# Two half-token FFNs around linear attention: token halves shifted by one, with the second half's last six down products and its norm placed after the first half's

**Trace summary.** One profiled execution on the slowest core, in us unless ns is written; L12 is line 12 of the kernel. 1 busy time (PEld: TensorE's weight loads), 2 busy tenths in 40 slices (PEclk: granted clock), 3 DMA queues, 4 the chain that ended last, 5 costly groups with the idle time before them and its releaser, 6 DMA issues.

```text
span 125.3 us, 2365 instructions; the slowest of 8 cores (123.9 to 125.3 us)
## 1 busy us (share of the span) xinstructions
PE 116.8 (93%) x860; PEld 106.4 (85%) x860; DVE 85.5 (68%) x180; ACT 66.6 (53%) x124; POOL 44.5 (36%) x54
## 2 busy tenths in 40 slices
PE   5999999999999999998998996998899999999991
PEld 5889899999899999998987895675589888898990
DVE  0667899869786696658886999999377762440451
ACT  4466882596744864684675789805045323232320
POOL 4010000472516433444597367979000043033200
PEclk9999999999999999999999999999999999999999
DMA  3999997764688327992000000000000000000001
GB/s 90 198 256 265 318 326 191 186 173 160 165 285 240 103 59 203 260 347 98 5 0 0 0 0 5 3 0 3 0 0 0 5 0 0 0 0 0 5 0 42
DMA packets 4187, 12.50 MB, mean 100 GB/s; under 512 B 592, under 2 KB 1232, under 8 KB 4048
## 3 DMA queue, kind: packets, MB, share of 16 engines
q1 hardware_dynamic: 3888, 12.19, 33.8%
q10 hardware_dynamic: 288, 0.16, 0.4%
HBM read 12.22 MB, written 0.13 MB: 99 GB/s over the span
## 4 chain that ended last, share of the span: by engine, by line
PE 33%; issue 19%; DVE 15%; POOL 14%; DMA 8%; ACT 7%; SPq 1%; POOLq 0%; DVEq 0%
POOL sil L427 12%; DMA raw<-in_w 8%; PE G L1201 5%; PE U L1201 5%; PE Y L1136 4%; PE Y L1138 3%; PE Y L1137 3%; DVE w_lo L782 3%; PE G L1205 2%; PE U L1205 2%; DVE raw L1037 2%; PE T L1217 2%; ACT L506 2%; DVE turned_sb L833 2%; DVE stats L743 1%
## 5 line engine op out<-in xcount | busy, mean ns | idle before, releaser
L427 POOL TENSOR_TENSOR sil<-sil,cb 128x512 f32<-128x512 f32 (+1 forms) x11 | 16.6, 1517 | 37.2 <-ACT sil L561 22.2
L782 DVE TENSOR_TENSOR w_lo<-raw,w_hi 128x1024 fp32r<-128x1024 f32 (+2 forms) x21 | 22.9, 1102 | 0.9 <-ACT w_hi L553 0.8
L1136 PE MATMUL Y<-w_hi,turned_sb 128*128 128x256 f32 x75 | 21.9, 291 | 0.9 <-DVE w_lo L782 0.4
L1137 PE MATMUL Y<-w_hi,turned_sb 128*128 128x256 f32 x75 | 20.9, 279 | 0.0
L1138 PE MATMUL Y<-w_lo,turned_sb 128*128 128x256 f32 x75 | 20.9, 278 | 0.0
L553 ACT CAST w_hi<-raw 128x1024 fp32r<-128x1024 f32 (+2 forms) x20 | 19.1, 973 | 2.8 <-DMA raw<-in_w 2.8
L578 ACT CAST turned_sb<-T 128x512 fp32r<-128x512 f32 (+2 forms) x21 | 11.3, 539 | 10.5 <-PE T L1217 8.3
L1136 PEld LDWEIGHTS Y<-w_hi,turned_sb 128*128 128x128 f32 x75 | 14.1, 188 | 1.9 <-DVE turned_sb L833 1.0
L803 DVE TENSOR_TENSOR T<-sil,U 128x512 f32<-128x512 f32 (+1 forms) x14 | 8.9, 637 | 10.0 <-POOL sil L427 9.8
L427 POOL TENSOR_TENSOR sil<-sil,comb 128x512 f32<-128x512 f32 (+1 forms) x5 | 5.4, 1076 | 25.9 <-ACT sil L564 25.9
L561 ACT ACTIVATE sil<-G 128x512 f32<-128x512 f32 (+1 forms) x14 | 7.8, 555 | 12.7 <-PE G L1138 12.6
(11 more groups left out here) (203 smaller groups left out, 271.6 us busy)
## 6 DMA issues: line engine op xcount, KB each, us to landing
raw<-in_w SPq DMA_DIRECT2D x15, 512.0 KB, 5.1
aw<-in_aw SPq DMA_DIRECT2D x1, 1280.0 KB, 10.0
raw<-in_w SPq DMA_DIRECT2D x3, 384.0 KB, 7.1
raw<-in_w SPq DMA_DIRECT2D x3, 256.0 KB, 3.7
cst<-in_consts SPq DMA_DIRECT2D x1, 514.5 KB, 6.8
x<-in_x ACTq DMA_DIRECT2D x1, 128.0 KB, 3.4
x<-in_x SPq DMA_DIRECT2D x1, 128.0 KB, 3.2
power_t<-in_decay_rows SPq DMA_DIRECT2D x1, 128.0 KB, 6.7
```

What stands on the lines that cost most here:

```text
L427: nc.gpsimd.tensor_tensor(by, by, weight, ALU.mult).then_inc(scaled_done, 1)
L782: nc.vector.tensor_tensor(piece(w_lo, i), raw[:, i % RAW, 0:n], piece(w_hi, i).bitcast(F32), ALU.subtract).then_inc(lo_done, 1)
L1136: nc.tensor.matmul(out, m_h, w_h, start=first, stop=False)
L1137: nc.tensor.matmul(out, m_l, w_h, start=False, stop=False)
```

**Timings so far.**

| what | value |
|---|---|
| time, median of 3 runs | 127.26 us |
| profiled execution, its own time | 127.42 us |
| span of its slowest core | 125.3 us (8 cores: 123.9 to 125.3) |
| PE / PEld busy | 116.8 / 106.4 us |
| DVE / ACT / POOL busy | 85.5 / 66.6 / 44.5 us |
| chain that ended last | PE 33%, issue 19%, DVE 15%, POOL 14%, DMA 8%, ACT 7% |

**Computes.**

```python
x = x + 0.5 * ffn(layernorm(x))
x = x + attn(layernorm(x))
x = x + 0.5 * ffn(layernorm(x))

def attn(x):                       # 4 sequences x 256 tokens x 256 channels, 16 heads of 16
    xx = concat([x[:, 1:2], x[:, :-1]]) - x          # the token before, minus this one
    r, k, v = (x + xx*tm_r) @ Wr.T, (x + xx*tm_k) @ Wk.T, (x + xx*tm_v) @ Wv.T
    g = sigmoid((x + xx*tm_g) @ Wg.T)
    # per head, token after token: o = r (S + u k v^T);  S = w S + k v^T
    o = wkv_scan(r, k, v, exp(-exp(time_decay)), time_first)
    return layernorm(o*g @ Wo.T) * ln_w + ln_b
def ffn(h):                        # 16 routed experts of 176, top 6 of 2 groups of 4; 2 shared
    return sum_e comb[:, e] * (silu(h Ge.T) * (h Ue.T)) @ De.T + shared(h)
```

**Modification.** The host hands each core its halves shifted by one: OWN now begins with the token ahead of the core's own first and ends one short of its last; that last token is PRE's last row. So v and k of rows 0 to 126 need no PRE token. The last four steps' downs (six tiles) are done for OWN alone, and their PRE halves follow after the last step's. OWN is added, normed, transposed and projected to v and k first; PRE's transposes stand between the v and the k projection. The last token's k and v are eight one-column products behind the g projection. The copies that make the spreading matrices move from the FFN's steps to the attention, as do the own rows of x, now fetched by two transfers. The order of gates, ups and table loads at the first FFN's end stays.

```diff
+LATE_DOWN = STEPS_1 - 4
+IT_SLOT = [s % TR for s in range(LATE_DOWN)] + [TR, 0, TR + 1, 1] + [s % TR for s in range(STEPS_1, STEPS)]
...
@@ sync
+            sp.wait_ge(ffn_added, 1)
+            sp.wait_ge(lo_done, PIECES)
+            sp.dma_start(x_own[0:P - 1, :], x[1:P, OWN, :]).then_inc(x_moved, 16)
+            sp.wait_ge(ffn_added, 2)
+            sp.dma_start(x_own[P - 1:P, :], x[P - 1:P, PRE, :]).then_inc(x_moved, 16)
...
@@ gpsimd, ahead of the loop that multiplies the state by r
+            pool.wait_ge(ha_first, 1)
+            pool.wait_ge(xm_done, K)
+            nc.gpsimd.tensor_tensor(xx[:, :, SEQ - 1:SEQ], ha[:, :, SEQ - 1:SEQ], ha[:, :, SEQ:SEQ + 1],
+                                    ALU.subtract).then_inc(xx_last_done, 1)
             pool.wait_ge(ha_pre, 1)
...
             nc.gpsimd.tensor_tensor(xm["v"][:, :, 0:P], xm["v"][:, :, 0:P], ha[:, :, 1:P + 1],
                                     ALU.add).then_inc(xm_pre_done, 1)
+            pool.wait_ge(xx_last_done, 1)
+            for i, m in enumerate("kv"):
+                nc.gpsimd.tensor_tensor(last_mix[:, i], xx[:, :, SEQ - 1], par(f"tm_{m}"), ALU.mult).then_inc(last_mixed, 1)
+            pool.wait_ge(last_mixed, 2)
+            for i in range(2):
+                nc.gpsimd.tensor_tensor(last_mix[:, i], last_mix[:, i], ha[:, :, SEQ], ALU.add).then_inc(last_mixed, 1)
             pool.wait_ge(r_out, 1)
...
@@ scalar
-                if SPREAD_AT <= s < SPREAD_AT + 3:
-                    spread_matrices(s - SPREAD_AT)
...
             norm_root(N_A0)
-            norm_root(N_A1)
-            spread_matrices(3)
             wait_all_split(act)
             act.wait_ge(h_turned, 3)
-            nc.scalar.copy(ha[:, :, P + 1:SEQ + 1], by_k(half(T[0], 0))).then_inc(ha_done, 1)
-            act.wait_ge(h_turned, 4)
...
+            nc.scalar.copy(ha[:, :, P:SEQ], by_k(half(T[0], 0))).then_inc(ha_done, 1)
+            norm_root(N_A1)
+            spread_matrices(0)
...
+            act.wait_ge(v_mm, 1)
+            nc.scalar.copy(v_hi[:, :, 1:P], by_k(half(U[0], 0))[:, :, 0:P - 1]).then_inc(v_hi_done, 1)
+            act.wait_ge(h_turned, 4)
+            nc.scalar.copy(ha[:, :, 0::SEQ], by_k(half(T[1], 0))[:, :, 1::P - 2]).then_inc(ha_first, 1)
+            nc.scalar.copy(ha[:, :, 1:P], by_k(half(T[1], 0))[:, :, 0:P - 1]).then_inc(ha_pre, 1)
+            act.wait_ge(k_mm, 1)
+            nc.scalar.copy(ks[:, :, 1:P], by_k(half(U[1], 0))[:, :, 0:P - 1]).then_inc(k_out, 1)
+            act.wait_ge(v_lo_done, 1)
+            nc.scalar.copy(v_t[:, :, 0:P - 1], by_k(half(U[0], 0))[:, :, 0:P - 1]).then_inc(v_out, 1)
             act.wait_ge(xx_pre_done, 1)
             scale_prefix("k")
...
-            scale_prefix("v")
             act.wait_ge(r_mm, 1)
             nc.scalar.copy(r_t[:], by_k(half(T[1], 0))).then_inc(r_out, 1)
+            spread_matrices(1)
+            scale_prefix("v")
             load_table(6, ACT.Exp)
             token_powers()
             act.wait_ge(xx_done, 1)
+            act.wait_ge(xx_last_done, 1)
             for k in range(K):
                 nc.scalar.activation(xm["g"][:, k, :], xx[:, k, P:SEQ], ACT.Copy,
                                      scale=par("tm_g", k)).then_inc(g_scaled, 1)
...
             channel_powers()
+            spread_matrices(2)
...
@@ vector
+            add_ffn(OWN, STEPS_1 - 1, x[:, OWN, :])
+            dve.wait_ge(ffn_added, 1)
+            norm_stats(N_A0, x[:, OWN, :])
+            norm_tokens(OWN)
+            add_ffn(PRE, STEPS_1 - 1, x[:, PRE, :])
+            dve.wait_ge(ffn_added, 2)
+            norm_stats(N_A1, x[:, PRE, :])
...
             v_low()
-            prep_weights()
+            mix_r()
             dve.wait_ge(dt_done, K)
             dve.wait_ge(k_out, 1)
             outer(0)
             scan(0, 0, UB)
+            prep_weights(1)
+            prep_mean_of_scaled()
             outer(1)
...
@@ tensor
+                halves = (OWN,) if s >= LATE_DOWN else range(passes)
                 for n, tile in enumerate(tiles):
...
+                    for t in halves:
+                        mm = down_half(s, n, tile, t, at)
                 mm.then_inc(down_done, 1)
...
+            def late_downs():
+                for s in range(LATE_DOWN, STEPS_1):
+                    for n, tile in enumerate(PAIRS[s]):
+                        mm = down_half(s, n, tile, PRE, SEQ)
+                mm.then_inc(pre_down_done, 1)
...
             def own_project(m, bank, done):
...
+                if m == "g":
+                    pe.wait_ge(last_mixed, 4)
+                    for i, of in enumerate("kv"):
+                        for c in range(K):
+                            for kk in range(K):
+                                mm = nc.tensor.matmul(bank[:, C + i * K + c:C + i * K + c + 1],
+                                                      aw[:, MIX.index(of), kk, c * P:(c + 1) * P],
+                                                      last_mix[:, i, kk:kk + 1], start=(kk == 0), stop=(kk == K - 1))
                 mm.then_inc(done, 1)
...
-            keep_clock(G[1], ident, WARM_NORM)
-            for t in (OWN, PRE):
-                turn_h(N_A0 + t, t, T[t], lambda bank, k: bank[:, k * P:(k + 1) * P])
+            late_downs()
+            turn_h(N_A0, OWN, T[0], lambda bank, k: bank[:, k * P:(k + 1) * P])
             keep_clock(G[1], ident, WARM_MIX)
             pe.wait_ge(aw_loaded, 16)
             pe.wait_ge(ha_done, 1)
             own_values_project(U[0], v_mm)
+            turn_h(N_A1, PRE, T[1], lambda bank, k: bank[:, k * P:(k + 1) * P])
             pe.wait_ge(xm_done, K)
             own_project("k", U[1], k_mm)
-            pe.wait_ge(spread_done, 4)
             pe.wait_ge(v_hi_done, 1)
             pe.wait_ge(v_lo_done, 1)
             spread_v(0)
+            spread_v(1)
             pe.wait_ge(xm_done, 2 * K)
             pe.wait_ge(ha_pre, 1)
             own_project("r", T[1], r_mm)
-            spread_v(1)
```

More of the change, by code:

```diff
@@ L169, in piece @@
             return part[:, off:off + n]
-        raw = sb("raw", [P, RAW, WIDE * K])
-        flat = raw[:].rearrange("p r w -> p (r w)")
+        raw_all = sb("raw_all", [P, RAW * WIDE * K + 8])
+        flat = raw_all[:]
+        raw = flat[:, 0:RAW * WIDE * K].rearrange("p (r w) -> p r w", r=RAW)
         at = [0]
@@ L177, in in_raw @@
             at[0] += n
[L178 removed]
+            assert at[0] <= RAW * WIDE * K + 8
             part = flat[:, at[0] - n:at[0]]
@@ L204, in macaron, with it_part, slot_free @@
         turned_sb = sb("turned_sb", [P, 2, TR, WIDE], F32R)
-        it_hi, it_lo = turned_sb[:, 0], turned_sb[:, 1]
-        spread_sb = sb("spread_sb", [P, 3 * D // 4, P], F32R)
-        spread_parts = [spread_sb[:, i * D // 4:(i + 1) * D // 4] for i in range(3)]
+        spread_sb = sb("spread_sb", [P, 3 * D // 4 * P], F32R)
+        spread_parts = [spread_sb[:, g * D // 4 * P:(g + 1) * D // 4 * P].rearrange("p (j m) -> p j m", m=P) for g in range(3)]
         spread_parts.append(turned_sb[:, 0, 0, :].rearrange("p (j m) -> p j m", m=P))
         def spread(j):
-            part, at = divmod(j, D // 4)
-            return spread_parts[part][:, at, :]
+            return spread_parts[j % QUADS][:, j // QUADS, :]
+        def it_part(part, s):
+            slot = IT_SLOT[s]
+            if slot < TR:
+                return turned_sb[:, part, slot, 0:width(s)]
+            at, n = (0, WIDE) if slot == TR else (2 * WIDE, SEQ)
+            return spread_sb[:, at + part * n:at + part * n + width(s)]
+        def slot_free(engine, s):
+            same = [q for q in range(s) if IT_SLOT[q] == IT_SLOT[s]]
+            if same:
+                engine.wait_ge(down_done, same[-1] + 1)
+            if s == STEPS_1:
+                engine.wait_ge(pre_down_done, 1)
         eps = sb("eps", [P, 1])
@@ L220, in macaron @@
         half_rstd = sb("half_rstd", [P, 1])
-        prep_stats = sb("prep_stats", [P, 1 + K, 6])
-        prep_mv = sb("prep_mv", [P, 1 + K, 2])
+        prep_stats = sb("prep_stats", [P, K, 6])
+        prep_mv = sb("prep_mv", [P, K, 2])
+        x_total, last_mix = sb("x_total", [P, 1]), sb("last_mix", [P, 2, K])
         wz_total = sb("wz_total", [P, K])
@@ L482, in _ @@
                 if b == 1:
-                    pool.wait_ge(ru_done, K)
-                    nc.gpsimd.tensor_tensor(own, own, ks[:, :, 1:P + 1], ALU.mult).then_inc(ruk_done, 1)
-                if b == 2:
                     pool.wait_ge(powers_done, K + 1)
                     nc.gpsimd.tensor_tensor(rw[:], r_t[:], power_c[:], ALU.mult).then_inc(rw_done, 1)
+                if b == 2:
+                    pool.wait_ge(ru_done, K)
+                    pool.wait_ge(last_out, 1)
+                    nc.gpsimd.tensor_tensor(own, own, ks[:, :, 1:P + 1], ALU.mult).then_inc(ruk_done, 1)
                 if b == 4:
-                    pool.wait_ge(ln_h, N_A0 + 1)
```

(119 more changed lines are left out.)

24 lines of the change are left out of this document (9 added, 15 removed).

**Forecast.** Bounds: the serial chain from last down to projections, then VectorE in the scan batches. A fifth batch at 79.8 instead of 78.45 us carries +1.3 us, the front's 1.1 us included; predicted 128.4 us (127.1 to 129.3).

**After the run.** The kernel now needs 3.8% more time.

| | before | after |
|---|---|---|
| time, median of 4 runs | 127.35 us (127.21 to 127.53) | 132.16 us (131.88 to 132.26) |
| ratio after / before | | 1.0376, 95% interval 1.0354 to 1.0398 |
| span of the profiled execution's slowest core | 125.3 us | 130.4 us |
| spans of its eight cores | 123.9 to 125.3 us | 127.3 to 130.4 us |

The change costs 4.8 us, 3.8%. The slices of the span after show where: VectorE (DVE) has a hole where it was packed, and TensorE's granted clock falls around it. (Each slice is a fortieth of the span, 3.26 us; digits are tenths.)

What follows compares the result with a forecast made beforehand.

Steps and rivals of the forecast that it cites:

- the forecast's own delay of 1.3 us: Fifth scan batch: starts at about 79.8 instead of 78.45 us, and VectorE, packed from there, carries +1.3 us to the end.
- the price of the one-column products: TensorE, at the g projection (1.16 us for eight products): eight more of one column add about 0.5 to 0.9 us.
- the late g mix: GpSimd, behind ScalarE's spreading copy (0.60) and prefix scaling (0.70): g mix at about 76.8 instead of 75.99 us.
- The gain at the front: First FFN's end: six PRE products leave the path (0.7 us), OWN skips PRE's 0.39 us; norm starts about 1.1 us earlier.

**Why the prediction was wrong.**

The main cause of the 4.8 us is the eight one-column products that compute the last token's k and v. They stand on TensorE between the g projection and the fifth scan batch's spread, for which VectorE waits, and they bring the lower clock. With them left out the kernel took 128.58 us against 132.16, 3.6 us less; put alone into the kernel before, they took it from 127.30 to 130.44 us.

- **The direction, and the place where the time goes: right.** Forecast was a slower kernel, 128.4 us (127.1 to 129.3), with an earlier norm given back on the way to g, so that the fifth batch starts late, at 79.8 us, and VectorE carries that to the end. VectorE did wait there, 2.66 us on a core that kept its clock and 3.98 on the slowest, in place of 0.18; the batch started at 80.13 and 82.30 us on these two, and from there to its end VectorE took 44.96 and 45.95 us where it had taken 44.68. (Added up, the forecast's own delay of 1.3 us gives 127.26 + 1.3 = 128.6 us, a little over the 128.4 it stated.)
- **The step that failed: the price of the one-column products, "eight more of one column, about 0.5 to 0.9 us".** They took 1.71 us at the higher clock. In float32 a product is two instructions here, 16 in all, and one costs 1.71 / 16 = 107 ns in the mean though it has one column. The estimate took the g projection's eight instructions for eight products, though they are four, counted eight more in place of 16, and let the one column make them cheap. The rows of the kernel before held the warning on the count: its idle products appear as 18 instructions for 9 products. With 1.71 us in the forecast's sum the delay is 0.81 for the late g mix + 1.71 = 2.5 us, and the time 127.26 + 2.5 = 129.8 us (an estimate), still 2.4 us short of 132.16: the clock, below, is most of that. The Trainium skill, "TensorE: Matmul & The Clock Gate", section "LDWEIGHTS (loading the stationary operand)", has a weight load's time go by its columns, P / 1.2 in ns; by that page an estimate for 128 columns is 107 ns, and sixteen would be 1.71 us. The trace agrees at the higher clock, where each of these 16 instructions has a load of 128 columns of its own; at the lower clock their records lie 213 ns apart, twice that, and the measurement decides. That the load sets their pace is argued from this, as no run changed its columns.
- **Not thought of: the clock.** The forecast had no term for it. On three to seven cores per run TensorE lost its clock of 2.4 GHz; in the profiled execution the five that did went to 1.2 GHz while these products ran, and stayed there for some 7 us. A core that lost it spans about 2 us more (129.7 to 130.4 against 127.3 to 127.8 us), and the slowest core sets the time. With the products moved ahead of the wait for the g mix, into 1.35 us in which TensorE stood idle, no core lost the clock, and all the work was done in 128.68 us. Of the 3.6 us, then, about 1.7 is the products' own time on the path, and the rest, about 1.9, goes with the clock (an estimate; the slowest core took 1.33 us longer than a core that kept its clock from the norm to the fifth batch, and 0.99 us longer behind it). What in the products brings the lower clock, their one column or only 1.7 us of products in that place, no run here tells.
- **The late g mix: right in its mechanism, its time partly luck.** It was put at 76.8 and came at 76.74 us on the slowest core, behind the spreading copy, the prefix scaling and the first state product, as forecast. But two misses meet there: the norm ahead of it was later than forecast (next point), and from the norm to the g mix it took 76.74 - 64.17 = 12.57 us where 76.8 - 63.85 = 12.95 was forecast (63.85 is the norm's 64.95 less the 1.1 us) and 75.99 - 64.95 = 11.04 had been. With ScalarE's second spreading copy and the prefix scaling for v moved back ahead of r's copy, beside the one-column products moved ahead of the wait, the time went from 128.68 to 127.68 us: about 1.0 us.
- **The gain at the front: right in its stretch, smaller in the whole.** From the first product of the down that is now halved to OWN's norm the kernel took 64.95 - 58.12 = 6.83 us before and 64.17 - 58.42 = 5.75 after, the forecast 1.1 us. But OWN's norm starts only 0.4 us earlier in the mean of the eight cores (64.27 to 63.85 us), as that down starts 0.7 us later (57.42 to 58.10): the first FFN's products run some 3% slower (86 or 87 starts in 10 us for 88 or 89). Making a buffer longer by 16 elements in place of 8, so that later ones move by 64 bytes and not 32, did not mend it (86 or 87 starts; 128.52 us, where 8 elements took 128.68). The cause of this stays open.

That the kernel without the products took 128.58 us, near the forecast of 128.4, is chance: the forecast had 0.5 to 0.9 us of them in it, and the gain at the front is 0.7 us smaller than it said.

**What to carry to other kernels.**

A product with one column is not a small product: count its instructions in the trace, and price each by what one with many columns takes there (107 ns beside 125 here), not by its columns. Work that comes late goes into a stretch where the engine already waits, ahead of that wait; here that alone gave back 3.5 of 4.8 us. When work is moved off one path, look at who now stands in front of whom on each in-order engine: two ScalarE operations behind one copy were worth 1.0 us.

**What the runs showed of the hardware.**

- Sixteen one-column float32 instructions of TensorE took 1.71 us at the higher clock, 107 ns each in the mean; eight with 128 columns 1.00 / 8 = 125 ns each (77.67 - 76.67). On the slowest core, where the clock fell at 79.3 us, the one-column records lie 112 ns apart before the fall and 213 behind it.
- TensorE's granted clock fell to its lower level (1.2 GHz) on some cores after 1.05 to 1.35 us of idling, the g projection and the one-column products, during these or up to 1.5 us behind them, and on the slowest core in a stretch that the rows record as fully busy (78 to 80 us). It fell on no core with the idling alone, nor with the one-column products filling it ahead of the g projection, and on fewer cores (1 to 4 of 8) with the idling filled by other products. The Trainium skill, "TensorE: Matmul & The Clock Gate", section "What's actually happening", has the gate set by how busy the engine has been recently. The runs agree only in part: the fall came more often where TensorE had idled first, but it also came without that stretch, while TensorE was recorded as busy.
- The changed kernel lost the clock on different cores in different runs, on some cores of a die and not on others, but on at least three of eight in all four of them, so that its time varied by only 0.4 us.
